# Reading a sorted edge list inside the first projection's stage, and the node rows during the sort

## The chip, the cores and the metric

The kernel is written in Bass for Trainium2 and runs on one core. The metric is device microseconds (us) of one execution: the median of 3 runs. The core has TensorE (PE), VectorE (DVE), ScalarE (ACT), GpSimd (POOL) and SyncE (SP), each with its own instruction stream, and 16 DMA engines that all streams share. Order between engines is made by semaphores alone.

## The reference

Four layers on 3125 nodes of 256 numbers with 50000 edges, each added to its input: a two-layer graph attention network, a top-two expert network that is gated by another graph attention, a relation attention over the first edge list, and a network of eight dense experts. What concerns the change is the start of the first layer:

```python
o = argsort(dst, stable=True); src, dst = src[o], dst[o]        # in the inputs: the list comes in order
h = layernorm(x) @ W1                                            # reshaped to 8 heads of 32
s, d = (h * att_src).sum(-1), (h * att_dst).sum(-1)
e = leaky_relu(s[src] + d[dst])                                  # self loops are added to the list
alpha = softmax of e over the edges with one dst
out = segment_sum(h[src] * alpha, dst) + b
```

## The kernel before, in words

**Stages.** `gnn_ffn_program` runs stages one after the other. Each stage is an `nc.Block()`: five instruction streams that start together and meet in a barrier at the end. After some of them `clear_semaphores` (L3249 to L3260) runs `all_engine_barrier` once for each run of neighbouring semaphore numbers that have come free.

**The sort (L137, `sort_edges`).** Edges are laid out as 416 chunks of 128 lanes, each chunk holding edges of one tile of 128 target nodes. The list of this kernel is already in order, so the short way is taken: VectorE counts the edges of each tile, GpSimd gathers two windows for each chunk, VectorE shifts them into place and SyncE stores the records (source, lane, target, type; 16 bytes each) to the DRAM tensor `g1_meta` (L420) and waits until they have landed.

**Loading the sorted list (L619, `load_sorted`), a stage of its own.** SyncE loads the records back as 104 partitions by 4 by 128 (`raw`), and for each chunk the target of the edge before and behind it (`edge`, 4 bytes each). VectorE turns them into: `vals` (source, lane, "last edge of its target"), which TensorE transposes into the columns `g.src`, `g.lane`, `g.block_last`; bf16 copies of lane and type (`small`); `resets`; four masks and two rows of links, made with two scans; and the row `g.slot_of`. SyncE stores small, resets, masks and links to DRAM in that order and waits for all nine stores (`kept`). The links are stored 4 bytes at a time.

**Loading the node rows (L1470, `load_x`), the next stage.** VectorE clears the last tile, SyncE loads `xs` (3125 rows of 1 KB) and waits.

**The first projection (L1528, `turn_and_project`, called by `graph_attention` under the name `c1_h`).** VectorE computes the statistics of the 25 tiles (`row_statistics`), normalizes tiles in groups of four (`normalize(i)`, L1599), and after the first group multiplies the attention vectors into the weights (`fold`). TensorE turns a group (`turn(i)`, eight transposes into `psX`, four banks taken in turn) two groups ahead of its projection (`project(i)`). ScalarE copies the turned rows out of PSUM and then the projected ones. SyncE issues its DMAs in one order: the 4 `loads` (weights, attention vectors, bias), the 24 `later_loads` (16 loads of masks and 8 of links, each of a fourth of the heads, read from what `load_sorted` stored), then for each of the seven groups, once its rows are out (`taken`), two stores into `table` in DRAM: 1 KB and 32 bytes of each row. The stage ends when all have landed. The next stages split the node scores (L2657) and then start the first convolution's gathers from `table` (L2449).

```python
for t0, w in groups if tables else ():
    sp.wait_ge(taken, (t0 + w) * each)
    for out, lo, hi, table in tables:
        sp.dma_start(table...[:, t0:t0 + w, lo:hi], out[:, t0:t0 + w, 0:hi - lo], ...).then_inc(sent, 16)
```

Of the kernel before, what the change touches and what calls it, by code (L numbers as in the profile page):

```python
# [6 lines left out]
F32 = mybir.dt.float32  # L7
BF16 = mybir.dt.bfloat16
# [128 lines left out]
def sort_edges(nc, c, g, dst_d, src_d, type_d, meta, packed_d=None):  # L137
# [11 lines left out]
    with ExitStack() as s:  # L149
# [69 lines left out]
        loaded = sem("loaded")  # L219
        dve = sem("dve")  # L220
# [12 lines left out]
        with nc.Block() as block:  # L233
# [385 lines left out]
def load_sorted(nc, c, g, meta):  # L619
# [3 lines left out]
    CP, nm = g.cp, g.name  # L623
    with ExitStack() as s:
        raw = s.enter_context(nc.sbuf_tensor(f"{nm}_raw", [CP, 4, P, FIELDS], I32))
        edge = s.enter_context(nc.sbuf_tensor(f"{nm}_edge", [CP, 4, 2], I32))
        vals = s.enter_context(nc.sbuf_tensor(f"{nm}_vals", [CP, 4, 4, P], F32))
        key = s.enter_context(nc.sbuf_tensor(f"{nm}_key", [CP, 4, P + 2], F32))
        small = s.enter_context(nc.sbuf_tensor(f"{nm}_small", [CP, 2, 4, P], BF16))
        same = s.enter_context(nc.sbuf_tensor(f"{nm}_same", [CP, 2, 4, P], F32))  # L630
        inner = s.enter_context(nc.sbuf_tensor(f"{nm}_inner", [CP, 2, 4, P], F32))
        outer = s.enter_context(nc.sbuf_tensor(f"{nm}_outer", [CP, 2, 4, P], F32))
        joined = s.enter_context(nc.sbuf_tensor(f"{nm}_joined", [CP, 2, 4, P], F32))
        masks = s.enter_context(nc.sbuf_tensor(f"{nm}_masks", [CP, 4, 4, P], BF16))
        links = s.enter_context(nc.sbuf_tensor(f"{nm}_links", [CP, 2, 4], F32))
        place = s.enter_context(nc.sbuf_tensor(f"{nm}_in_block", [CP, 2, 4], F32))
        place_int = s.enter_context(nc.sbuf_tensor(f"{nm}_in_block_int", [CP, 4], I32))
        tile_row = s.enter_context(nc.sbuf_tensor(f"{nm}_tile_row", [1, 2, g.chunks], F32))
        slot_row = s.enter_context(nc.sbuf_tensor(f"{nm}_slot_row", [1, g.blocks], F32))
        masked = s.enter_context(nc.semaphore(f"{nm}_meta_masked"))  # L640
        reset_ready = s.enter_context(nc.semaphore(f"{nm}_meta_reset_ready"))
        resets = s.enter_context(nc.sbuf_tensor(f"{nm}_resets", [CP, 2, 4, P], F32))
        narrowed = s.enter_context(nc.semaphore(f"{nm}_meta_narrowed"))
        kept = s.enter_context(nc.semaphore(f"{nm}_meta_kept"))
        named = [(0, g.lane_rows)] + ([(1, g.type_rows)] if g.type_rows is not None else [])
        psB = s.enter_context(nc.psum_tensor(f"{nm}_psB", [P, 4, 512], F32))
        loaded = s.enter_context(nc.semaphore(f"{nm}_meta_loaded"))
        dve = s.enter_context(nc.semaphore(f"{nm}_meta_dve"))
        ready = s.enter_context(nc.semaphore(f"{nm}_meta_vals"))
        turned = s.enter_context(nc.semaphore(f"{nm}_meta_turned"))  # L650
        with nc.Block() as block:
            @block.sync
            def _(sp):
                rows = g.chunks * P
                sp.dma_start(raw[:, :, :, :].rearrange("p g l f -> p g (l f)"),
                             meta[1:1 + rows, :].rearrange("(g p l) f -> p g (l f)", g=4, l=P)).then_inc(loaded, 16)

                before = meta[0:rows, :].rearrange("(g p l) f -> p g l f", g=4, l=P)[:, :, 0, 2:3]
                after = meta[2:2 + rows, :].rearrange("(g p l) f -> p g l f", g=4, l=P)[:, :, P - 1, 2:3]
                sp.dma_start(edge[:, :, 0:1], before, allow_slow_non_contiguous=True).then_inc(loaded, 16)  # L660
                sp.dma_start(edge[:, :, 1:2], after, allow_slow_non_contiguous=True).then_inc(loaded, 16)
                sp.wait_ge(narrowed, len(named))
                for k, rows_d in named:
                    sp.dma_start(rows_d.rearrange("(g p) l -> p g l", g=4), small[:, k, :, :]).then_inc(kept, 16)
                if g.reset_rows is not None:
                    sp.wait_ge(reset_ready, 2)
                    sp.dma_start(g.reset_rows, resets[:, :, :, :]).then_inc(kept, 16)
                sp.wait_ge(masked, 1)
                for n in range(4):
                    sp.dma_start(g.mask_rows[n].rearrange("(g p) l -> p g l", g=4), masks[:, n, :, :]).then_inc(kept, 16)  # L670
                for n in range(2):
                    sp.dma_start(g.link_rows[n].rearrange("(g p) -> p g", g=4), links[:, n, :],
                                 allow_slow_non_contiguous=True).then_inc(kept, 16)
                sp.wait_ge(kept, 16 * (len(named) + 6 + (g.reset_rows is not None)))

            @block.vector
            def _(v):
                step = Steps(nc, v, dve)
                v.wait_ge(loaded, 48)
                for k in range(2):  # L680
                    nc.vector.tensor_copy(vals[:, k, :, :], raw[:, :, :, k]).then_inc(ready, 1)
                for k, _ in named:
                    nc.vector.tensor_copy(small[:, k, :, :], raw[:, :, :, (1, 3)[k]]).then_inc(narrowed, 1)
                nc.vector.tensor_copy(key[:, :, 0:1], edge[:, :, 0:1])
                nc.vector.tensor_copy(key[:, :, P + 1:P + 2], edge[:, :, 1:2])
                step.link(nc.vector.tensor_copy(key[:, :, 1:P + 1], raw[:, :, :, 2]))
                for q in range(4):
                    step.mark(nc.vector.tensor_scalar(place[:, 0, q:q + 1], c.number[0:CP, :], float(q * CP), None, ALU.add))
                for n in range(2):
                    step.mark(nc.vector.tensor_tensor(same[:, n, :, :], key[:, :, 1:P + 1], key[:, :, 2 * n:2 * n + P],  # L690
                                                      ALU.is_equal))
                step.mark(nc.vector.memset(outer[:, :, :, :], 0.0))
                v.wait_ge(dve, step.n)
                for n in range(2 if g.reset_rows is not None else 0):
                    nc.vector.tensor_scalar(resets[:, n, :, :], same[:, n, :, :], -NEG, NEG, ALU.mult,
                                            ALU.add).then_inc(reset_ready, 1)
                step.link(nc.vector.tensor_copy(place_int[:, :], place[:, 0, :]))
                step.link(nc.vector.tensor_scalar(place_int[:, :], place_int[:, :], g.block - 1, None, ALU.bitwise_and))
                step.mark(nc.vector.tensor_scalar(place[:, 0, :], place_int[:, :], 0, None, ALU.is_gt))
                step.mark(nc.vector.tensor_scalar(place[:, 1, :], place_int[:, :], g.block - 1, None, ALU.is_lt))  # L700
                v.wait_ge(dve, step.n)
                ends = ((0, 0), (1, P - 1))
                for n, edge_lane in ends:
                    step.mark(nc.vector.tensor_tensor(same[:, n, :, edge_lane], same[:, n, :, edge_lane], place[:, n, :],
                                                      ALU.mult))
                v.wait_ge(dve, step.n)
                nc.vector.tensor_scalar(vals[:, 3, :, :], same[:, 1, :, :], -1.0, 1.0, ALU.mult, ALU.add).then_inc(ready, 1)
                step.link(nc.vector.tensor_copy(inner[:, :, :, :], same[:, :, :, :]))
                for n, edge_lane in ends:
                    step.mark(nc.vector.memset(inner[:, n, :, edge_lane:edge_lane + 1], 0.0))  # L710
                    step.mark(nc.vector.tensor_copy(outer[:, n, :, edge_lane:edge_lane + 1],
                                                    same[:, n, :, edge_lane:edge_lane + 1]))
                v.wait_ge(dve, step.n)
# [2594 lines left out]
```

## Time and profile before

| | us |
|---|---|
| median of 3 runs | 3827.27 (3822.75 to 3832.05) |
| profiled execution, its own time | 3825.09 |
| its span, first to last instruction | 3823.3 |
| PE, DVE, ACT, POOL busy | 2525.3, 2382.4, 1119.0, 1826.4 |
| mean granted TensorE clock | 0.784 of 2.4 GHz |

The span is the time from the first to the last instruction on the core. No engine is busy all the time; each stage has its own limit. Times of instructions below are counted from the span's start. A name such as `SPq` is an engine's own instruction queue: for SyncE the issue of DMAs.

### The profile page before, as it was taken

How to read it: one execution, taken by the hardware profiler on the slowest of the kernel's cores; microseconds unless marked ns; L12 is line 12 of the kernel's file. 1: busy time of each engine (PE TensorE's matmuls, PEld its weight loads, DVE VectorE, ACT ScalarE, POOL GpSimd, SP SyncE). 2: the span in 40 equal slices, each digit the busy share in tenths (PEclk: the TensorE clock that was granted, in tenths of full speed). 3: DMA queues.
4: the chain of work that ended last, by engine and by line, in shares of the span. 5: the costliest groups of instructions: out<-in, count | busy, mean ns of one | idle time of the engine just before them, and what ended most of it. 6: DMA issues, size and time to landing. Idle time of an engine off the chain costs nothing. (4 is left out here: it accounts for less than half of the span.)

```text
span 3823.3 us, 48476 instructions
## 1 busy us (share of the span) xinstructions
PE 2525.3 (66%) x11025; PEld 1608.1 (42%) x11026; DVE 2382.4 (62%) x6409; ACT 1119.0 (29%) x2852; POOL 1826.4 (48%) x1895
## 2 busy tenths in 40 slices
PE   0346566533665651799976748888827853899998
PEld 0224344322443330566654523333315642655556
DVE  4457778757776658244436578888869998333323
ACT  0224334313554550355531100000004530232233
POOL 1077777336777753477710037777718962000000
PEclk9968778766887775699977855555559986799999
DMA  1455555314445542322321149999946740200000
GB/s 42 117 134 130 130 133 131 65 39 132 131 126 121 136 93 65 56 34 34 58 31 44 61 162 350 346 345 338 352 106 197 222 138 30 56 1 0 0 0 34
DMA packets 360104, 451.31 MB, mean 118 GB/s; under 512 B 97169, under 2 KB 299943, under 8 KB 359807
## 3 DMA queue, kind: packets, MB, share of 16 engines
q0 software_dynamic: 82944, 223.79, 22.3%
q1 hardware_dynamic: 253694, 205.13, 18.2%
q10 hardware_dynamic: 23296, 20.46, 1.8%
q8 instruction: 66, 1.08, 0.1%
q14 instruction: 104, 0.84, 0.1%
HBM read 370.35 MB, written 78.88 MB: 117 GB/s over the span
## 5 line engine op out<-in xcount | busy, mean ns | idle before, releaser
L2449 POOL DMA_INDIRECT c_a_rows<-table,g_src_col x832 | 808.6, 972 | 379.6 <-issue 236.4
L1049 POOL DMA_INDIRECT r_a_rows<-table,r_a_slot x416 | 395.3, 950 | 460.9 <-DVE r_a_slot L970 328.6
L2556 PE MATMUL c_a_psA<-c_a_rows,c_a_onehot 128*128 128x273 f32 (+1 forms) x1664 | 522.2, 451 | 86.2 <-ACT c_a_rows L2491 62.0
L1078 PE MATMUL r_a_psE<-r_query_parts,r_a_onehotT 128*128 x1248 | 341.9, 412 | 144.1 <-DVE r_store L1014 98.2
L2338 DVE TENSOR_TENSOR c_agg<-c_agg,c_a_psA 128x273 f32 (+1 forms) x832 | 355.7, 427 | 104.1 <-PE c_a_psA L2556 69.9
L2556 PEld LDWEIGHTS c_a_psA<-c_a_rows,c_a_onehot 128*128 128x128 f32 x1664 | 324.3, 215 | 207.0 <-ACT c_a_rows L2491 107.5
L2481 ACT ACTIVATE c_a_onehot<-iota,g_lane_col 128x128 f32<-128x128 f32 x832 | 265.7, 390 | 293.9 <-PE c_a_psA L2556 280.2
L2449 POOL DMA_INDIRECT t_a_rows<-table,g_src_col x288 | 272.7, 947 | 149.2 <-issue 84.1
L3126 DVE SCALAR_TENSOR_TENSOR xs<-l_e_psY,l_gate,xs 128x256 f32 (+1 forms) x200 | 83.5, 477 | 345.9 <-PE l_e_psY L3066 345.6
L1361 POOL TENSOR_TENSOR r_c_rows<-r_c_rows,r_store 128x256 f32<-128x256 f32 x312 | 233.9, 779 | 104.2 <-DMA r_c_rows<-spill 102.2
L3087 ACT ACTIVATE l_e_hidden<-l_e_psH,l_bias,l_scale 128x512 f32<-128x512 f32 (+1 forms) x224 | 162.8, 732 | 359.8 <-PE l_e_psH L3054 359.4
L1427 PE MATMUL r_c_psA<-r_c_rows,r_c_onehot 128*128 128x261 f32 x832 | 212.9, 399 | 62.5 <-DVE r_c_onehot L1438 28.1
L1078 PEld LDWEIGHTS r_a_psE<-r_query_parts,r_a_onehotT 128*128 128x128 bf16 x1248 | 121.5, 120 | 212.5 <-issue 159.5
L1427 PEld LDWEIGHTS r_c_psA<-r_c_rows,r_c_onehot 128*128 128x128 f32 x832 | 151.6, 192 | 123.6 <-DVE r_agg L1451 74.8
L3054 PE MATMUL l_e_psH<-l_xT,l_w 128*128 (+2 forms) x448 | 182.8, 553 | 7.9 <-PEq L3200 7.8
L3054 PE MATMUL l_e_psH<-l_e_hidden,l_w 128*128 128x512 f32 (+1 forms) x448 | 181.1, 547 | 0.0
L3066 PE MATMUL l_e_psY<-l_wo,l_e_hidden 128*128 128x256 f32 x800 | 180.7, 379 | 0.0
L1303 ACT ACTIVATE r_b_val<-r_b_ps 104x512 f32<-104x512 f32 x4 | 2.4, 597 | 602.0 <-PE r_b_ps L1263 602.0
L2328 DVE TENSOR_TENSOR c_a_rows<-c_a_rows 128x256 f32<-128x256 f32 x416 | 170.3, 420 | 3.4 <-ACT c_a_rows L2514 3.4
L2538 PE MATMUL c_a_psE<-c_node_parts,c_a_onehotT 128*128 x832 | 95.9, 187 | 111.2 <-DVE c_a_onehotT L2316 108.8
L3066 PEld LDWEIGHTS l_e_psY<-l_wo,l_e_hidden 128*128 128x128 f32 x800 | 151.4, 190 | 38.3 <-issue 10.3
L1451 DVE TENSOR_TENSOR r_agg<-r_agg,r_c_psA 128x261 f32 x416 | 156.8, 420 | 12.7 <-PE r_c_psA L1427 10.3
(607 smaller groups left out, 4516.1 us busy)
## 6 DMA issues: line engine op xcount, KB each, us to landing
spill<-r_a_rows SPq DMA_DIRECT2D x104, 512.0 KB
r_c_rows<-spill SPq DMA_DIRECT2D x104, 512.0 KB, 4.7
c_a_lanes<-g_lane_rows SPq DMA_DIRECT2D x208, 128.0 KB, 3.3
c_a_rows<-table,g_src_col POOLq DMA_INDIRECT x832
r_a_lanes<-g_lane_rows ACTq DMA_DIRECT2D x104, 128.0 KB
t_a_lanes<-g_lane_rows SPq DMA_DIRECT2D x72, 128.0 KB
r_a_kinds<-g_type_rows ACTq DMA_DIRECT2D x104, 64.0 KB
r_a_rows<-table,r_a_slot POOLq DMA_INDIRECT x416
```

The costliest lines, as they stand in the source:

```text
L1049: nc.gpsimd.indirect_dma_start(out=rows[:, b, k, :], out_offset=None, in_=table[:, :], in_offset=bass.IndirectOffsetOnAxis(ap=slot[:, b, k ...
L1078: last = nc.tensor.matmul(psE[:, h, n, i * NV:(i + 1) * NV], onehotT[:, h, k, :], nodes_flat[:, bass.ds(tiles[k] * (PARTS * NV) + part * N ...
L1361: last = nc.gpsimd.tensor_tensor(per_head, per_head, store_flat[:, bass.ds((q * K + k) * W, heads)].unsqueeze(2) .broadcast_to([P, heads, ...
L1427: nc.tensor.matmul(ps[:, (K * b + k) % BANKS, 0:AW], onehot[:, b, k, :], weighted, start=True, stop=True).then_inc(summed, 1)
L2328: nc.vector.tensor_tensor(per_head, per_head, mine[:, width:width + H].unsqueeze(2) .broadcast_to([P, H, width // H]), ALU.mult).then_inc( ...
L2338: nc.vector.tensor_tensor(place, place, psA[:, n % BANKS, 0:RW], ALU.add).then_inc(added, 1)
L2449: nc.gpsimd.indirect_dma_start(out=rows[:, q % RQ, k, 0:width + H], out_offset=None, in_=table[:, :], in_offset=bass.IndirectOffsetOnAxis( ...
L2481: nc.scalar.activation(onehot[:, q % RING, k, :], c.iota[:, :], ACT.Abs, bias=g.lane[:, chunk:chunk + 1], scale=-1.0).then_inc(measured, 1)
L2556: nc.tensor.matmul(psA[:, n % BANKS, 0:RW], onehot[:, q % RING, k, :], rows[:, q % RQ, k, :], start=True, stop=True).then_inc(summed, 1)
L3054: last = nc.tensor.matmul(psA[:, banks[layer] + m, 0:tiles * P], weights[:, e, k, m * P:(m + 1) * P], src, start=(k == 0), stop=(k == inpu ...
L3066: last = nc.tensor.matmul(psB[:, e % 2, t // 2, (t % 2) * D:(t % 2 + 1) * D], bufs[-1][:, e % 2, k, t * P:(t + 1) * P], last_w[:, e, k, :] ...
L3087: nc.scalar.activation(bufs[layer][:, e % 2, m, 0:tiles * P], psA[:, banks[layer] + m, 0:tiles * P], func, bias=bias[:, e, m:m + 1], scale ...
```

## The change

1. `load_x` goes. `xs` is allocated before the sort; VectorE clears its last tile as the sort's first instruction, and ScalarE issues the two loads (`load_rows`) in the sort's first block, once the sort's own input loads have landed. The wait for them stands ahead of the row statistics of `c1_h`.
2. `load_sorted` goes. Its work becomes the class `LoadBeside`, which `turn_and_project` of `c1_h` runs as a second task on three streams.
3. On SyncE the stage begins with the three loads of the list (`fetch`), then the 4 `loads`, then `keep`: wait for the masks, store masks, links, lane and type rows and resets, and wait until all nine have landed. Only then come the `later_loads` and the stores into `table`.
4. On VectorE the work is cut into steps, each ended by a `yield`. One step follows each tile of the first normalized group, two follow each later tile, until the step that yields `True`; the rest runs after the last normalized tile.
5. On TensorE the transposes of the first column stand ahead of `turn(0)`, those of the other two behind the last projection. The three columns share one PSUM bank, so `psX` has three banks in this call instead of four.

```diff
-def load_sorted(nc, c, g, meta): ...
+class LoadBeside:
+    def vector(self, v):
+        for q in range(4):
+            step.mark(nc.vector.tensor_scalar(place[:, 0, q:q + 1], c.number[0:CP, :], float(q * CP), None, ALU.add))
+        step.mark(nc.vector.memset(outer[:, :, :, :], 0.0))
+        yield
...
+        v.wait_ge(self.loaded, 48)
+        nc.vector.tensor_copy(self.columns[:, 0, :, :], raw[:, :, :, 0]).then_inc(self.column_ready, 1)
+        yield
...
+        v.wait_ge(self.chain, step.n)
+        v.sem_inc(self.masked, 1)
+        for k in range(2):
+            nc.vector.tensor_copy(self.small[:, k, :, :], raw[:, :, :, (1, 3)[k]]).then_inc(self.narrowed, 1)
+            yield
+        v.wait_ge(self.column_turned, 1)
+        step.mark(nc.vector.tensor_copy(g.src[:, :], self.ps[:, 0:4 * CP]))
+        step.mark(nc.vector.tensor_copy(self.columns[:, 1, :, :], raw[:, :, :, 1]))
+        yield
...
+        step.mark(nc.vector.tensor_tensor(tile_row[:, 1, :], tile_row[:, 1, :], tile_row[:, 0, :], ALU.mult))
+        yield True
+        v.wait_ge(self.column_turned, 2)
+        step.link(nc.vector.tensor_copy(g.lane[:, :], self.ps[:, 0:4 * CP]))
+        v.sem_inc(self.column_ready, 1)
+        yield
...
+        v.wait_ge(self.column_turned, 3)
+        step.link(nc.vector.tensor_copy(g.block_last[:, :], self.ps[:, 0:4 * CP]))
+
+    def tensor(self, pe):
+        for k in range(3):
+            pe.wait_ge(self.column_ready, k + 1)
+            for q in range(4):
+                last = self.nc.tensor.transpose(self.ps[:, q * CP:(q + 1) * CP], self.columns[:, k, q, :],
+                                                self.c.ident[0:CP, 0:CP])
+            last.then_inc(self.column_turned, 1)
+            yield
+
+    def fetch(self, sp):
+        sp.dma_start(self.raw..., meta...).then_inc(self.loaded, 16)
+        sp.dma_start(self.edge[:, :, 0:1], before, ...).then_inc(self.loaded, 16)
+        sp.dma_start(self.edge[:, :, 1:2], after, ...).then_inc(self.loaded, 16)
+
+    def keep(self, sp):
+        sp.wait_ge(self.masked, 1)
+        for n in range(4):
+            sp.dma_start(g.mask_rows[n]..., self.masks[:, n, :, :]).then_inc(self.kept, 16)
+        for n in range(2):
+            sp.dma_start(g.link_rows[n]..., self.links[:, n, :], ...).then_inc(self.kept, 16)
+        sp.wait_ge(self.narrowed, 2)
+        for k, rows_d in ((0, g.lane_rows), (1, g.type_rows)):
+            sp.dma_start(rows_d..., self.small[:, k, :, :]).then_inc(self.kept, 16)
+        sp.wait_ge(self.reset_ready, 2)
+        sp.dma_start(g.reset_rows, self.resets[:, :, :, :]).then_inc(self.kept, 16)
+        sp.wait_ge(self.kept, 16 * 9)
@@ sort_edges
+                nc.vector.memset(xs[:, NT - 1, :], 0.0).then_inc(blank, 1)
+            @block.scalar
+            def _(act):
+                act.wait_ge(loaded, 16 * (2 + (type_d is not None) + 2 * short_way))
+                act.wait_ge(blank, 1)
+                load_rows(act, xs, x_d, c.x_loaded)
@@ turn_and_project, stream of SyncE
+                if load_beside is not None:
+                    load_beside.fetch(sp)
                 for dst, source in loads: ...
+                if load_beside is not None:
+                    load_beside.keep(sp)
                 for dst, source in later_loads: ...
@@ stream of VectorE, in normalize(i), behind each tile
+                        for _ in range(1 if i == 0 else 2):
+                            if not held:
+                                held.extend([True] if next(load_steps, True) else [])
...
+                        v.wait_ge(c.x_loaded, 32)
                     row_statistics(nc, v, step, x, stats, moments, rstd, asked, rooted)
@@ stream of TensorE
+                load_steps = load_beside.tensor(pe) if load_beside is not None else iter(())
+                next(load_steps, None)
                 turn(0)
                 turn(1)
...
+                for _ in load_steps:
+                    pass
@@ gnn_ffn_program
-            load_sorted(nc, c, g1, meta)
         clear_semaphores(nc)
-        load_x(nc, w["x"], xs)
```

## Rows read from the trace of the kernel before

**Rows 1.** Windows, two stretches: from, to, length, busy time (instructions) by engine, clock, DMA share, GB/s.
```profile
85.40:129.90 44.50, 2.61 (x12) 1.97 (x12) 16.82 (x49) 0.05 (x1) 0.00 (x0) 1.00 0.43 115
129.90:180.70 50.80, 31.57 (x150) 26.35 (x150) 22.24 (x89) 19.91 (x66) 0.00 (x0) 1.00 0.56 115
```
**Rows 2.** Timeline, 78 to 131 us: start, length, engine, line, tiles, count [idle before].
```profile
78.92 0.32 SPq L420 DMA_DIRECT2D g_meta<-g_records  x1
...
85.46 0.31 SPq L655 DMA_DIRECT2D g_raw<-g_meta  x1
...
93.08 1.16 DVE L681 CAST g_vals<-g_raw 104x512 f32<-104x512 int32 x2 [14.24 <-DMA g_edge<-g_meta]
...
105.67 1.84 SPq L670 DMA_DIRECT2D g_mask_rows<-g_masks  x4
...
107.55 1.01 SPq L672 DMA_DIRECT2D g_link_rows<-g_links  x2
...
116.73 0.27 DVE L1478 MEMSET xs<- 128x256 f32 x1 [6.25 <-PEq L3260]
...
129.88 8.26 DVE L1519 BATCH_NORM_STATS2 c_h_stats<-xs 128x6 f32<-128x256 f32 x25 [12.89 <-PEq L1474]
```
**Rows 3.** Waits of SyncE's queue, 78 to 182 us: us in total, times, longest.
```profile
SPq L651 <- DMA g_link_rows<-g_links: 6.2, 1, 6.2
...
SPq L444 <- DMA g_meta<-g_records: 5.8, 1, 5.8
...
SPq L1590 <- DMA table<-c_node_ends: 1.7, 1, 1.7
```
**Rows 4.** Timeline of VectorE in the stage c1_h.
```profile
141.73 1.38 DVE L1599 TENSOR_SCALAR c_h_normed<-xs,c_h_moments,c_h_rstd 128x256 f32<-128x256 f32 x4
143.03 1.43 DVE L2641 TENSOR_TENSOR c_prod<-c_weights,c_att 128x256 f32<-128x256 f32 x4
...
146.04 6.88 DVE L1599 TENSOR_SCALAR c_h_normed<-xs,c_h_moments,c_h_rstd 128x256 f32<-128x256 f32 x21 [0.15 <-DVE c_weights L2645]
```
**Rows 5.** Groups by line, 85.4 to 116 us: busy us, mean ns | idle before.
```profile
L683 DVE CAST g_small<-g_raw 104x512 bf16<-104x512 int32 x2 | 1.2, 630 | 0.0
L681 DVE CAST g_vals<-g_raw 104x512 f32<-104x512 int32 x2 | 1.2, 621 | 14.2 <-DMA g_edge<-g_meta 14.2
L692 DVE MEMSET g_outer<- 104x1024 f32 x1 | 0.9, 912 | 0.2 <-issue 0.2
...
L707 DVE TENSOR_SCALAR g_vals<-g_same 104x512 f32<-104x512 f32 x1 | 0.4, 427 | 0.0
```
**Rows 6.** Timeline of SyncE's queue in c1_h: later loads, last table stores.
```profile
131.74 9.66 SPq L1579 DMA_DIRECT2D c_masks<-g_mask_rows  x16
141.44 3.97 SPq L1579 DMA_DIRECT2D c_links<-g_link_rows  x8
...
172.79 0.36 SPq L1583 DMA_DIRECT2D table<-xs  x1
173.20 0.51 SPq L1583 DMA_DIRECT2D table<-c_node_ends  x1
...
178.47 0.46 SPq L1583 DMA_DIRECT2D table<-c_node_ends  x1
```
**Rows 7.** Windows: an idle sort, the load of x, one pair of table stores.
```profile
14.20:27.00 12.80, 0.00 (x0) 0.00 (x0) 12.45 (x40) 0.00 (x0) 0.00 (x0) 1.00 0.03 13
117.00:129.80 12.80, 0.00 (x0) 0.00 (x0) 0.00 (x0) 0.00 (x0) 0.00 (x0) 1.00 0.75 250
172.80:176.60 3.80, 3.80 (x18) 3.17 (x17) 0.00 (x0) 2.09 (x10) 0.00 (x0) 1.00 0.47 142
```
**Rows 8.** Timeline of TensorE and ScalarE: column transposes; turn(1), project(0), later ones; last row.
```profile
100.75 0.96 PE L749 MATMUL g_psB<-ident,g_vals 104*128 104x104 f32 x4 [5.36 <-DVE g_vals L707]
...
147.47 1.97 PE L1641 MATMUL c_h_psX<-ident,c_h_normed 128*128 128x128 f32 x8 [2.34 <-DVE c_h_normed L1599]
149.24 4.87 PE L1653 MATMUL c_h_psP<-c_weights,c_xT 128*128 128x272 f32 x16
...
163.02 1.04 PE L1641 MATMUL c_h_psX<-ident,c_h_normed 128*128 128x128 f32 x8
...
177.39 0.18 ACT L1689 ACTIVATE c_node_ends<-c_h_psP 128x16 f32<-128x16 f32 x1
```
**Rows 9.** Windows: 40 us of the first convolution's main loop.
```profile
340.00:380.00 40.00, 24.02 (x99) 15.40 (x97) 30.51 (x88) 14.82 (x40) 30.55 (x32) 0.79 0.51 131
```

More of the change, by code:

```diff
@@ L616, in _ @@
                     either(sp, mybir.EngineType.SP, sync_windows, lambda sp: sp.sem_inc(skipped, 1))
[L619 to L713, printed above, removed]
-                for n in range(2):
-                    a = (slice(None), slice(None, None, -1)) if n else (slice(None), slice(None))
-                    flat = [t[:, n, :, :].rearrange("p g l -> p (g l)")[a] for t in (joined, inner, outer)]
-                    step.mark(nc.vector.tensor_tensor_scan(flat[0], flat[1], flat[2], 0.0, ALU.mult, ALU.add))
-                v.wait_ge(dve, step.n)
-                for n, edge_lane in ends:
-                    step.mark(nc.vector.tensor_scalar(masks[:, n, :, :], same[:, n, :, :], -NEG, NEG, ALU.mult, ALU.add))
-                    step.mark(nc.vector.tensor_scalar(masks[:, 2 + n, :, :], joined[:, n, :, :], -NEG, NEG, ALU.mult,
-                                                      ALU.add))
-                    step.mark(nc.vector.tensor_scalar(links[:, n, :], joined[:, n, :, P - 1 - edge_lane], -NEG, NEG,
-                                                      ALU.mult, ALU.add))
-                v.wait_ge(dve, step.n)
-                v.sem_inc(masked, 1)
-                in_blocks = [1, g.blocks, g.block]
-                by_block = [tile_row[:, n, :].rearrange("p (b c) -> p b c", c=g.block) for n in range(2)]
-                step.mark(nc.vector.tensor_scalar(slot_row[:, :], c.iota[0:1, 0:g.blocks], float(NT - 1), None, ALU.add))
-                step.mark(nc.vector.tensor_copy(g.first_tile[:, :], g.tile_of[:, g.block::g.block]))
-                step.link(nc.vector.tensor_copy(tile_row[:, 0, :], g.tile_of[:, :]))
-                step.link(nc.vector.tensor_tensor(by_block[1], by_block[0],
-                                                  by_block[0][:, :, 0:1].broadcast_to(in_blocks), ALU.is_equal))
-                step.link(nc.vector.memset(by_block[1][:, 0, :], 0.0))
-                step.link(nc.vector.tensor_tensor(by_block[0], slot_row[:, :].unsqueeze(2).broadcast_to(in_blocks),
-                                                  by_block[0], ALU.subtract))
-                step.link(nc.vector.tensor_tensor(tile_row[:, 1, :], tile_row[:, 1, :], tile_row[:, 0, :], ALU.mult))
-                step.link(nc.vector.tensor_tensor(g.slot_of[:, :], tile_row[:, 1, :], g.tile_of[:, :], ALU.add))
-                v.wait_ge(turned, 3)
-                nc.vector.tensor_copy(g.block_last[:, :], psB[:, 3, 0:4 * CP])
-                nc.vector.tensor_copy(g.src[:, :], psB[:, 0, 0:4 * CP])
-                nc.vector.tensor_copy(g.lane[:, :], psB[:, 1, 0:4 * CP])
-            @block.tensor
-            def _(pe):
-                for n, k in enumerate((0, 1, 3)):
-                    pe.wait_ge(ready, n + 1)
-                    for q in range(4):
-                        last = nc.tensor.transpose(psB[:, k, q * CP:(q + 1) * CP], vals[:, k, q, :],
-                                                   c.ident[0:CP, 0:CP])
-                    last.then_inc(turned, 1)
@@ L1594, in _ @@
                 step = Steps(nc, v, dve)
+                load_steps, held = load_beside.vector(v) if load_beside is not None else iter(()), []
                 def normalize(i):
@@ L1668, in _ @@
                         turn(i + 2)
+                for _ in load_steps:
+                    pass
             @block.scalar
```

169 lines of the change are left out of this document (142 added, 27 removed).

## The prediction

> **What bounds the kernel now.** I read the page first (busy shares, slices), then the timeline of the first 185 us, since the change touches nothing behind them, then SyncE's own waits, and last windows for the DMA engines. The page shows no single bound: each stage has its own. The stretch from 85.4 to 129.9 us is the one to look at: in 44.5 us VectorE works 16.8, TensorE 2.6, ScalarE and GpSimd nothing [rows 1]. It is a chain of landings: the records are loaded back (85.46 to 93.08), VectorE works on them to 105.67, SyncE stores and waits for the links' landing, semaphores are cleared, `xs` is loaded, and at 129.88 the statistics start [rows 2]. The stage c1_h behind it (129.9 to 180.7) has TensorE busy 31.6 and VectorE 22.2 of 50.8 us [rows 1], so VectorE has room for a second task. The gathers behind it are paced by GpSimd (32 gathers a window of 40 us, 30.55 busy, the same count in every such window) [rows 9]; they start when the stages before end, so what the start gains or loses passes through one to one.
>
> I count in c1_h from the statistics' start (before: 129.88) and call that t.
>
> **Part 1: what goes.** The sort's store is issued at 78.92 + 0.32 and SyncE waits 5.8 us, to 85.04 [rows 2, 3]. Before, the statistics start at 129.88. After, a semaphore clearing and a new stage lie between. What these cost shows behind the list's stage: SyncE's wait for the links ends at 107.55 + 1.01 + 6.2 = 114.76, the next stage's first instruction starts at 116.73 [rows 2, 3]: 2.0 us. So c1_h starts at 87.0, and 129.88 - 87.0 = 42.9 us go. The change shifts semaphore numbers, so one run more or less of them may have to be cleared; I put 0.5 us either way on that.
>
> **Part 2: the node rows during the sort.** The load took from 117.0 to 129.8 at a DMA share of 0.75 [rows 7]. It is now issued at about 14.3, behind the sort's input loads. From 14.2 to 27.0 the DMA share is 0.03 and VectorE works 12.45 of 12.8 us [rows 7]: the load is hidden by VectorE's counting, and has until 87 to land. ScalarE has nothing else in that stretch, so nothing is queued behind its wait. If that cover failed (the load slowing VectorE's reads or a refill of code), it could cost at most its own 12.8 us; I take 0 and keep 2 for the range. The memset of `xs` moves ahead of the sort's first instructions: its row is 0.27 us [rows 2], and the second load of the successors waits for a later memset on the same stream, so 0.2 us are lost. Sum so far: -42.7.
>
> **Part 3: when the masks are ready.** SyncE's stream is now serial: list, weights, wait for `masked`, nine stores, wait for them, 24 loads, 14 table stores. So VectorE's time to `masked` counts. To the first normalized tile: 141.73 - 129.88 = 11.85 [rows 2, 4]. The list's work took from 93.08 to the masks' first store at 105.67, 12.6 us [rows 2]; of this the two bf16 casts (1.07 from start to start), the lane column (0.54) and the last-edge column (0.34) now come later (their durations: 630, 621 and 427 ns, overlapping a little [rows 5]), which leaves 10.6. Twelve tiles come before `masked`: 12 x 6.88/21 = 3.9. The fold takes 146.04 - 143.03 = 3.0 [rows 4]. Sum: t = 11.85 + 10.6 + 3.9 + 3.0 = 29.4. The list itself landed 7.6 us after its first load [rows 2], long before VectorE reaches it at t = 18, and the weights, issued 1.4 us later than now, are wanted at t = 15 instead of 13.2; both are hidden by the statistics. VectorE's waits on its own chain were all in the 12.6 us already; with tiles between them they can only shrink, by perhaps 1 us.
>
> **Part 4: the stores and their landing.** Masks and links take 107.55 + 1.01 - 105.67 = 2.9 us to issue, and the links land 6.2 us after [rows 2, 3]: t = 29.4 + 2.9 + 6.2 = 38.5. Lane, type and reset rows (624 KB) are issued in these 6.2 us. The lower end is 38.5, if their bytes run inside the links' wait; the upper is that they come behind it: the sort's 832 KB landed in 5.8 [rows 3], so 624 KB would add at most some 3 us. I take 38.6. By the Trainium skill (DMA: Bandwidth & Descriptors, "Queues, rings and completion order") a semaphore increment lands only after every earlier write of that DMA engine; by it the last three stores could not be reported before the links, which leaves the sum at 38.5. The same page ("Anatomy of one DMA") gives about 2 us as the fixed cost of a DMA, most of it the write's receipt; by that figure, as an estimate, the wait would end at t = 34.3 and the forecast be 4 us lower. The trace disagrees: 6.2 us passed for two stores of 1.6 KB [rows 3], and the sum goes by the trace.
>
> **Part 5: the later loads.** They take 145.41 - 131.74 = 13.7 us of SyncE's queue [rows 6]. Before they were hidden (the first table store had to wait for the first group's rows); now they stand between `kept` and the table: t = 38.6 + 13.7 = 52.3.
>
> **Part 6: the table stores.** Before, they were issued as the groups came out and the last landed at 178.93 + 1.7 = 180.6, t = 50.75 [rows 3, 6]. After, six of seven groups' rows are out when SyncE gets to them, so they go back to back. One pair takes 0.92 us to issue [rows 6], but 0.47 x 3.8 = 1.79 us of all DMA engines, of whole packets [rows 7]. 6.25 pairs (the last group has one tile of four) at 1.75 are 10.9 us; with 1.0 from issue to the first byte and 0.75 from the last byte to the semaphore (the 1.7 of [rows 3] less the transfer) that is 12.7, so the last lands at t = 65.0. The other bound is the issue: 6 x 0.92 + 1.3 + 1.7 = 8.5, t = 60.8. I take 65.0, as the DMA engines' time is the longer of the two. The stage gets longer by 65.0 - 50.75 = 14.2 us.
>
> **Sum.** -42.7 + 14.2 = -28.5 us. On the profiled execution (3825.1, a span of 3823.3 and 1.8 around it) that gives 3796.6; the median of the runs is 2.2 higher, 3827.3, and from it I forecast 3798.8, as 3799.
>
> **Part 7: the compute chain beside it, hidden by SyncE.** The first column's transposes stand ahead of `turn(0)` and wait for VectorE's fifth step. t: first group 11.85 + 1.3, its four steps 1.9 (the memset is 0.91 of it [rows 5]), fold 3.0, a tile 0.33 and a cast 0.54 = 18.9; transposes 0.96 and `turn(0)` 1.97 [rows 8] to 21.9. `turn(1)` needs the second group: 18.05 + 4 x 0.33 + 3.4 for steps 5 to 10 = 22.8, and `project(0)` starts at 24.6, before at 149.24 (t = 19.4): 5.2 later. Groups follow at 4.54 us; the third group of tiles is ready in time (29.3 for a want at 29.4), the fourth, with eight steps of about 5 us among its tiles, about 1.9 late. Later groups have only tiles left. So the last rows are out 7.1 later than now (177.57, t = 47.7 [rows 8]): t = 54.8, before SyncE would ask for them at about 57.8 even in the issue-bound case. VectorE's remaining columns end near t = 57.5. With three `psX` banks each turn still finds its bank: the copies it waits for are those the projection before has waited for. If SyncE's queue were free, this chain would set the end: -42.7 + 7.1 = -35.6.
>
> **Rivals.**
> *A. SyncE's queue isn't last; VectorE's steps are.* For it: table stores could slip in if the later loads were issued faster than before. Against: nothing shortens the order in which SyncE issues, and 13.7 + 6.2 + 2.9 us are all measured. Time: 3827.3 - 35.6 = 3791.7. Chance 0.12.
> *B. The chain on SyncE is longer than its rows.* The 624 KB come behind the links (+3), the masks' loads, which ran at a share above 1 beside nothing else, meet them, and table stores read and write at 2 us a pair (+1.5); the load of x costs the sort 2. Time: 3798.8 + 7 = 3806. Chance 0.17.
> *C. Slower than before: the granted clock of the first convolution.* In its main loop TensorE is busy 24.0 of 40 us at a clock of 0.79 [rows 9], a mix of the two levels. If its earlier start, or the other rhythm of work before it, left the clock at 1.2 GHz (0.50) there, the same work would be 24.0 x 0.79/0.50 = 38 of 40 us, and with its waits for VectorE it would replace GpSimd as what paces the loop; the loop (185 to about 720 us) would have to grow by 28.5 of 535 us, 5.3%, before the whole is slower, and at 10% the time would be 3799 + 53 = 3852. Against: the loop's clock is set by its own pauses, and those before its start (all of the sort) did not keep it low. Chance 0.03.
> *D. The change doesn't do what it says:* the x load isn't hidden but delays c1_h. It has 60 us more than it needs. Chance 0.01, 3812.
>
> **How the numbers follow.** The forecast has 0.67: SyncE's chain with its bounds, 3794 (issue-bound table) to 3803. A 0.12, B 0.17, C 0.03, D 0.01. The range takes in A and most of B, and the spread of the runs (9 us among three): 3789 to 3810. About 0.2% (7.7 us) is what a measurement of this kernel can tell from no change. Faster needs less than 3819.6: all of the forecast, A, B and D, less 0.03 for what I have overlooked: 0.94. Slower 0.04, same 0.02.
>
> **What would show it.** The statistics start at 87 (within 1). No DMA of x in c1_h, and the sort's last store still issued within 0.5 us of 78.9 + 0.2. The first mask store at t = 29 to 30 (116 to 117). A wait of SyncE for the links or resets of 5 to 8 us, then 24 loads in 13 to 14 us. The table stores in one run with the DMA engines at a share near 1 from about t = 53 to 64, and the next stage at about 87 + 65.6 = 152.6, now 181.2. TensorE's last projection must end before that run does: if the chain's last step is a projection, A is right. If the gathers of the first convolution aren't spaced as now, C. I'm wrong if SyncE's wait is under 4 us or over 10, or if the table stores take the issue's 8.5 us.

## The result, and the profile after

The changed kernel takes 3798.38 us, the median of 4 runs (3791.24 to 3803.26); the kernel before took 3826.79 beside it, the median of 4. The ratio is 0.9925 (95% interval 0.991 to 0.994). The forecast was 3799. A second comparison, 6 runs against 11, gave 0.9929 (0.9914 to 0.9945).

The runs of one kernel spread over 9 to 17 us here, so the comparison of totals can't judge single terms. The time, from the span's start, at which GpSimd issues the first gather of the first convolution can: everything that was changed lies ahead of it. From there the 832 gathers of both convolutions (416 each, with a projection between) take 1220.2 to 1223.2 us in all twelve profiles of this study. Two profiles of the changed kernel have their first gather at 158.7 and 158.0, so a difference under 0.7 us says nothing. The view of the gathers' tile (least, median and greatest ns of one, then the first's start and the last's end) has for before, and then for after:
```profile
L2449 POOL DMA_INDIRECT c_a_rows<-table,g_src_col x832: 942/946/1645, 184.9 to 1406.7; - x167
```
```profile
L2505 POOL DMA_INDIRECT c_a_rows<-table,g_src_col x832: 942/946/1647, 158.7 to 1381.5; - x167
```
The first gather comes 26.2 us earlier and the last one 25.2. The medians differ by 28.4 us; what is over 26 is less than the runs' spread. The two profiled executions differ by less: their spans are 3823.3 and 3801.1 us, 22.2 apart. After leads by 30.7 us at the last gather of the next attention (`t_a_rows`, 1926.1 and 1895.4), where another clock level adds some 5 us (last section), and loses 8.5 us behind it, where nothing was changed; no run shows what decides that.

Lines chosen from the timeline of after, in order of time (start, us, engine and line; the times of SyncE, SPq, are issue alone), answer to [rows 2, 4, 6, 8]:
```profile
14.91 7.07 ACTq L1520 DMA_DIRECT2D xs<-in_x  x1
...
79.16 0.32 SPq L429 DMA_DIRECT2D g_meta<-g_records  x1
87.09 8.26 DVE L1555 BATCH_NORM_STATS2 c_h_stats<-xs 128x6 f32<-128x256 f32 x25 [8.02 <-PEq L3317]
110.95 5.98 PE L1705 MATMUL c_h_psP<-c_weights,c_xT 128*128 128x272 f32 x16
115.55 1.95 SPq L795 DMA_DIRECT2D g_mask_rows<-c_h_load_masks  x4
117.54 1.08 SPq L797 DMA_DIRECT2D g_link_rows<-c_h_load_links  x2
119.65 0.52 SPq L803 DMA_DIRECT2D g_reset_rows<-c_h_load_resets  x1
127.32 8.06 SPq L1622 DMA_DIRECT2D c_masks<-g_mask_rows  x16
135.43 2.99 SPq L1622 DMA_DIRECT2D c_links<-g_link_rows  x8
138.46 0.39 SPq L1626 DMA_DIRECT2D table<-xs  x1
140.26 0.18 ACT L1745 ACTIVATE c_node_ends<-c_h_psP 128x16 f32<-128x16 f32 x1
145.54 0.62 SPq L1626 DMA_DIRECT2D table<-xs  x1
146.21 1.16 SPq L1626 DMA_DIRECT2D table<-c_node_ends  x1
147.41 0.61 SPq L1626 DMA_DIRECT2D table<-xs  x1
150.32 0.43 SPq L1626 DMA_DIRECT2D table<-c_node_ends  x1
155.03 0.37 DVE L2719 TENSOR_TENSOR c_own<-c_node_ends 128x200 f32<-128x200 f32 x1 [12.78 <-PEq L1612]
```
Four of SyncE's waits in after (total, times, longest), which answer to [rows 3]:
```profile
SPq L795 <- DVEq L731: 24.6, 1, 24.6
SPq L1622 <- DMA g_reset_rows<-c_h_load_resets: 7.1, 1, 7.1
SPq L453 <- DMA g_meta<-g_records: 5.8, 1, 5.8
SPq L1633 <- DMA table<-c_node_ends: 3.7, 1, 3.7
```
And windows of after (length, busy us and count of PE, PEld, DVE, ACT, POOL, then granted clock, DMA share, GB/s), which answer to [rows 7, 9]:
```profile
14.40:27.00 12.60, 0.00 (x0) 0.00 (x0) 12.23 (x38) 0.00 (x0) 0.00 (x0) 1.00 0.79 263
127.30:138.40 11.10, 11.10 (x55) 9.31 (x54) 0.00 (x0) 6.55 (x26) 0.00 (x0) 1.00 1.15 153
147.40:149.30 1.90, 0.00 (x0) 0.00 (x0) 0.00 (x0) 0.00 (x0) 0.00 (x0) 0.50 1.13 284
340.00:380.00 40.00, 24.22 (x100) 15.71 (x99) 30.89 (x89) 15.28 (x40) 30.55 (x32) 0.80 0.50 131
```
Read together: the node rows move while VectorE counts. The statistics start at 87.09. VectorE has the masks ready at 115.5; SyncE has waited 24.6 us for them. From then on SyncE's queue sets the end. It issues nine stores, waits 7.1 us for them, issues 24 loads without a pause and 14 table stores with none to speak of, and waits 3.7 us for the last. ScalarE has finished the last row at 140.44, before SyncE asks for it. While the table stores run, the DMA engines are at a share of 1.13. (The share adds up the times of all packets; it passes 1 where an engine has more than one under way.)

### The profile page after: what moved, and what is told of

Its sections match the earlier page's. It is cut to its first block and busy times, and to the rows that moved or that the text cites. A ratio compares the mean times of both kernels' runs of the same rounds, so it can differ in the third digit from the quotient of the medians.

```text
span 3801.1 us, 48491 instructions
## 1 busy us (share of the span) xinstructions
PE 2515.3 (66%) x11025; PEld 1601.4 (42%) x11026; DVE 2379.4 (63%) x6409; ACT 1117.8 (29%) x2852; POOL 1827.5 (48%) x1895
## 5 line engine op out<-in xcount | busy, mean ns | idle before, releaser
L3144 ACT ACTIVATE l_e_hidden<-l_e_psH,l_bias,l_scale 128x512 f32<-128x512 f32 (+1 forms) x224 | 162.7, 731 | 359.4 <-PE l_e_psH L3111 359.0
L1504 DVE TENSOR_TENSOR r_agg<-r_agg,r_c_psA 128x261 f32 x416 | 158.7, 421 | 14.7 <-PE r_c_psA L1480 11.8
```

What stands on the lines that cost most here:

```text
L3144: nc.scalar.activation(bufs[layer][:, e % 2, m, 0:tiles * P], psA[:, banks[layer] + m, 0:tiles * P], func, bias=bias[:, e, m:m + 1], scale ...
```

## The experiments

All the experiments are judged by the first gather (before 184.9, after 158.7). Totals are given where a kernel had several runs: e1 to e8 had one run each, and single runs of before itself gave 3811.03 and 3826.63 beside them.

### The two parts alone

`e1_x_only` is the kernel before with nothing but the move of the x load into the sort. `e2_list_only` is the changed kernel with the x load put back in a stage of its own.
```diff
  # e1, from before
+ @block.scalar (sort_edges): load_rows(act, xs, x_d, c.x_loaded)
- load_x(nc, w["x"], xs)
+ v.wait_ge(c.x_loaded, 32)      # c1_h, ahead of the statistics
  # e2, from after
- load_rows(act, xs, x_d, c.x_loaded)
+ load_x(nc, w["x"], xs)         # between the sort and c1_h
```


> The kernel before with one part of the change alone: the node rows are loaded during the sort, the list keeps its own stage. Measured by the first gather of the first convolution (before 184.93, after the change 158.72). My theory: the load's stage goes and costs the sort 0.2 us, so the statistics start at 117.0 instead of 129.9 and the first gather at 172.0. Rival (the load isn't free beside the sort: it holds up VectorE or the gathers of the windows): the sort's last store comes more than 1 us later than 78.9, and the first gather after 173.

> The changed kernel with the node rows loaded in their own stage again, so only the list's work is moved. My theory: the two parts add. The load's stage costs 13.1 us again, the first gather is at 158.7 + 13.1 = 171.8, so moving the list's work alone is worth 184.9 - 171.8 = 13.1 us of the 31.3 us that its stage took (85.5 to 116.7), since SyncE's chain in the projection's stage gives the rest back. Rival (the list's work is worth most of its stage): the first gather before 160.

The same view of the gathers, for e1 and for e2:
```profile
L2460 POOL DMA_INDIRECT c_a_rows<-table,g_src_col x832: 942/949/1645, 171.7 to 1394.9; - x167
```
```profile
L2511 POOL DMA_INDIRECT c_a_rows<-table,g_src_col x832: 942/946/1646, 171.4 to 1391.6; - x167
```
I had put them at 172.0 and 171.8. The x load brings 13.2 us and the list's part 13.5: together 26.7, where the whole change brings 26.2. The parts add within what two profiles of one kernel differ by, so neither waits for the other, and the load is hidden whole: it cost 12.8 us of transfer plus its stage's ends. In e2 SyncE's waits for the stores and for the table are 6.6 and 3.8 us, nearly those of after (7.1 and 3.7), so the x load has no part in their being other than forecast.

### Why nine stores take 11.8 us instead of 9.2

`e3_links_first` issues the two link stores ahead of the four mask stores. `e7_links_flat` writes each link row as one run of 1664 bytes instead of in 4-byte pieces. The run is read from one partition, so its values are not the links: e7 leaves that part of the computation out.
```diff
  # e3
+ for n in range(2): sp.dma_start(g.link_rows[n]..., self.links[:, n, :])
  for n in range(4): sp.dma_start(g.mask_rows[n]..., self.masks[:, n, :, :])
- for n in range(2): sp.dma_start(g.link_rows[n]..., self.links[:, n, :])
  # e7
- sp.dma_start(g.link_rows[n].rearrange("(g p) -> p g", g=4), self.links[:, n, :])
+ sp.dma_start(g.link_rows[n].rearrange("(a n) -> a n", a=1),
+              self.joined[0:1, n, :, :].rearrange("p g l -> p (g l)")[:, 0:g.chunks])
```


> The changed kernel with the two stores of 4-byte links ahead of the four stores of masks; nothing else. SyncE's wait for the nine stores was 7.1 us after the last issue. Theory 1 (the links' 4-byte writes are slow to complete, whatever stands behind them): they now have 4 us more before the wait, which falls to 2.5 to 4 us, and the first gather comes 3 to 4.5 us earlier, at 154.2 to 155.7. Theory 2 (the wait belongs to the bytes or to the last store, the resets): the wait stays at 6.5 to 7.5 and the first gather at 158.2 to 159.

> The changed kernel with the two rows of links stored as one run of 1664 bytes each instead of 416 of 4 bytes (their values are then not the links; that part of the computation is left out). Theory 1 (the 4-byte writes keep the DMA engines occupied at almost no bytes for 4 to 6 us, and what is issued behind them waits): SyncE's wait for the nine stores falls from 7.1 to 2 to 3 us and the first gather comes 4 to 5.5 us earlier, at 153.2 to 154.7. Theory 2 (the wait is that of any store of this size to DRAM): the wait stays above 6 us.

SyncE's wait and the last store's issue in e3:
```profile
SPq L1622 <- DMA g_reset_rows<-c_h_load_resets: 3.3, 1, 3.3
...
119.81 3.57 SPq L803 DMA_DIRECT2D g_reset_rows<-c_h_load_resets  x1
```
The wait is shorter, but the issue of one store took 3.57 us instead of 0.52. From the first mask or link store to the end of the wait are 126.66 - 115.71 = 10.95 us (after: 127.32 - 115.55 = 11.77). The first gather is at 158.1, which is inside what the changed kernel itself shows (158.0 and 158.7). Neither theory holds as it was stated: the time stays, and only changes its name from wait to issue. The windows of the DMA engines in after show where it is:
```profile
121.00:122.00 1.00, 1.00 (x9) 0.74 (x8) 1.00 (x4) 0.51 (x4) 0.00 (x0) 1.00 0.56 6
122.00:123.00 1.00, 1.00 (x8) 0.88 (x7) 1.00 (x5) 1.00 (x2) 0.00 (x0) 1.00 0.31 6
123.00:124.00 1.00, 1.00 (x6) 0.84 (x5) 1.00 (x5) 0.53 (x3) 0.00 (x0) 1.00 0.82 34
124.00:125.00 1.00, 1.00 (x6) 0.81 (x6) 0.65 (x3) 0.46 (x2) 0.00 (x0) 1.00 0.38 38
125.00:126.00 1.00, 1.00 (x6) 0.80 (x5) 0.00 (x0) 0.46 (x2) 0.00 (x0) 1.00 0.67 205
```
and in e3:
```profile
120.00:121.00 1.00, 0.75 (x4) 0.28 (x2) 0.94 (x3) 0.54 (x3) 0.00 (x0) 1.00 0.87 7
121.00:122.00 1.00, 0.53 (x5) 0.53 (x6) 1.00 (x4) 0.24 (x2) 0.00 (x0) 1.00 0.93 20
...
124.00:125.00 1.00, 1.00 (x6) 0.83 (x5) 0.82 (x3) 0.46 (x2) 0.00 (x0) 1.00 1.03 290
```
In after the engines are partly busy for four microseconds (121 to 125) and move 6 to 38 GB/s; in e3 they are nearly fully busy from 119 to 123 and move 7 to 55. I take these for the link stores' 4-byte writes, 832 of them. Large stores issued behind them wait, and then move at 205 to 290 GB/s. In e7 the same microseconds, and its wait:
```profile
120.00:121.00 1.00, 1.00 (x6) 0.83 (x5) 0.94 (x4) 0.53 (x3) 0.00 (x0) 1.00 0.93 230
121.00:122.00 1.00, 0.85 (x6) 0.44 (x5) 1.00 (x4) 0.46 (x2) 0.00 (x0) 1.00 0.75 205
...
SPq L1622 <- DMA g_reset_rows<-c_h_load_resets: 2.9, 1, 2.9
```
The wait falls from 7.1 us (6.7 in the changed kernel's second profile) to 2.9, and the first gather comes at 154.5, 3.5 to 4.2 earlier. So some 4 of the 7 us of the stores' landing are the price of the small writes; the 2.9 that are left are those of the other stores. (e7 also reads the link rows from one partition instead of 104; no run parts the two.) The Trainium skill (DMA: Bandwidth & Descriptors, "Back-pressure in remote DMA") says of transfers between cores that stalled writes also stall the other queues of their engine. Here SyncE issued all the stores, on one queue and to DRAM, so no run shows what another queue would feel; what they show is that 624 KB of large stores had to wait behind 3.3 KB.

### What the table's small stores cost

`e8_ends_doubled` stores each group's 32-byte half rows a third time, to a tensor of its own.
```diff
  for out, lo, hi, table in tables: sp.dma_start(table...[:, t0:t0 + w, lo:hi], out...)
+ sp.dma_start(extra...[:, t0:t0 + w, lo:hi], out[:, t0:t0 + w, 0:hi - lo])
```


> The changed kernel with a further store of 32 bytes a row (to another tensor in DRAM) beside each of the seven pairs of table stores: the small half of the pair is doubled. Theory 1 (the table stores are bound by the DMA engines, and 512 writes of 32 bytes cost them some 0.5 us, the rest of a pair of 1.85 us over the 1.3 us of its 512 KB): the run of stores gets 3 to 4 us longer and the first gather comes at 161.7 to 162.7. Theory 2 (a pair's time is that of the 512 KB alone, or of SyncE's issue): within 1 us of 158.7.

The first gather came at 161.2, 2.5 us later than in after (3.2 than in its second profile), for 6.25 further stores of 512 writes: 0.4 to 0.5 us each. The run of stores took 18.8 us, from the first issue to the last landing, for 16.0. That is above the rival's 1 us and 0.5 us short of the range that my theory gave (161.7 to 162.7). In after, a pair of 512 KB and 16 KB comes every 1.8 to 1.9 us ((147.41 + 0.61) - (145.54 + 0.62) = 1.86, three such steps alike), which is the 284 GB/s of the window above. By e8, as an estimate, about a fifth of that time is the small half, with 3% of the bytes.

### Order and rhythm in the stage

`e4_table_ahead2` issues the table stores of the first two groups into the wait for the nine stores, ahead of the 24 loads. `e6_steps_first` lets VectorE do sixteen of the list's steps behind the first tile of the second group, instead of two behind each.
```diff
  # e4
- load_beside.keep(sp)           # with its wait for the nine stores
- for dst, source in later_loads: sp.dma_start(dst, source, ...)
+ load_beside.keep(sp)           # without it
  for k, (t0, w) in enumerate(groups):
+     if k == 2:
+         load_beside.wait_kept(sp)
+         for dst, source in later_loads: sp.dma_start(dst, source, ...)
  # e6
- for _ in range(1 if i == 0 else 2):
+ for _ in range(1 if i == 0 else 16 if t0 == 4 and t == t0 else 2):
```


> The changed kernel with the first two groups' four table stores ahead of the wait for the nine stores and of the 24 later loads; the other five groups behind them. Theory of the forecast (SyncE's order sets the end; the DMA engines are idle during the wait): two pairs at 1.85 us leave the end of the chain and fill the wait, and the first gather comes 3 to 5 us earlier, at 153.7 to 155.7. Rival A (TensorE's and VectorE's chain or the engines' total work sets the end): 158 to 159.

> The changed kernel with 16 of the list's steps behind the first tile of the second group (two before), so that the masks are ready with 7 or 8 tiles fewer ahead of them and TensorE's second group and first projection come some 6 us later. Forecast's theory (SyncE's chain from the masks on sets the end, TensorE's chain has 11 us to spare): the first mask store 2.3 to 2.7 us earlier (113), the first gather 2 to 3 us earlier, at 155.9 to 156.7. Rival A (TensorE's chain sets the end): the first gather 5 to 6 us later, at 164.

In e4 the first gather is at 155.8, 2.9 us earlier, 0.1 short of what I expected: SyncE's wait fell from 7.1 to 1.9, but the loads behind it took 13.3 us to issue instead of 11.1. In e6:
```profile
113.96 1.95 SPq L795 DMA_DIRECT2D g_mask_rows<-c_h_load_masks  x4
...
SPq L1626 <- ACT c_node_ends L1745: 4.0, 4, 1.6
...
156.66 0.97 POOL L2505 DMA_INDIRECT c_a_rows<-table,g_src_col  x1 [97.88 <-POOLq L2714]
```
The masks are stored 1.6 us earlier (I wanted 2.3 to 2.7) and the first gather comes 2.0 earlier, inside what I had put down. TensorE's second group starts 9.0 us later (118.2 for 109.2, I had said some 6), and SyncE now waits 4.0 us for ScalarE's rows: the compute chain and SyncE's chain are level in this version, so the 11 us to spare that I had given the compute chain were too many. The rival, a first gather at 164, is out.

### Taking the later loads out

If SyncE's queue ends the stage, the 24 loads of masks and links need not stand in it: the gathers don't want them, only the convolution's first scan does. `e9_late_tables` has SyncE issue them in the convolution's stage, behind its first eight lane loads; `e10_late_slow` does the same with one list step a tile instead of two. Both ran beside the changed kernel, five or six times each.
```diff
  # c1_h
- later_loads = more_loads + tables.loads()
+ later_loads = more_loads; load_beside.wait_kept(sp) at the stage's end
  # the convolution, SyncE
+ if q == 8:
+     for dst, source in tables.loads(): sp.dma_start(dst, source).then_inc(tables.late, 16)
  # VectorE, ahead of the first scan
+ v.wait_ge(tables.late, 16 * len(tables.loads()))
  # e10 as well
- for _ in range(1 if i == 0 else 2):
+ for _ in range(1):
```


> The changed kernel again, beside two versions that go further. Both theories: 0.992 to 0.994 of before, some 26 us less, the first gather at 158.7.

> The changed kernel with the 24 later loads (masks and links) taken out of the projection's stage: SyncE issues them in the first convolution's stage, behind its first eight loads of lanes, and VectorE waits for them ahead of its first scan. Forecast's theory (SyncE's chain set the end of the stage; without the 24 loads TensorE's and ScalarE's chain does, as in rival A): the table stores go out as the groups come, the first gather is at 147 to 149, and the whole is 9 to 11 us less than the changed kernel. Rival (given back: the loads only move and hold up the lanes, the gathers or the first scan in the convolution): the first gather at 148, but the last gather of the first convolution no more than 3 us earlier than in the changed kernel.

> As e9, with one of the list's steps behind each tile instead of two from the second group on. If TensorE's chain now sets the end and VectorE's steps hold it up: the second and fourth group of tiles come 1.5 to 3 us earlier and the first gather 1.5 to 3 us before that of e9. Rival (what is late now is something else, the stores or the columns left over): within 0.7 us of e9, or later.

The gathers and the first scan of e9, and SyncE's issues (the last table store, and the loads in their new place):
```profile
L2512 POOL DMA_INDIRECT c_a_rows<-table,g_src_col x832: 942/946/1973, 147.8 to 1370.3; - x167
...
L2403 DVE TENSOR_TENSOR_SCAN c_a_fwd<-c_masks,c_a_psZ x39: 394/407/422, 193.3 to 1380.3; 128x128 f32<-128x128 bf16 x26, 32x128 f32<-32x128 bf16 x13
...
141.43 0.46 SPq L1628 DMA_DIRECT2D table<-c_node_ends  x1
...
160.59 15.84 SPq L2525 DMA_DIRECT2D c_masks<-g_mask_rows  x16
176.47 5.91 SPq L2525 DMA_DIRECT2D c_links<-g_link_rows  x8
...
SPq L1628 <- ACT c_node_ends L1749: 11.8, 6, 3.6
```
The first gather is 10.2 us earlier than in the changed kernel beside it (10.9 than in after), the last one of the first convolution 10.7 (680.6 for 691.3) and the last of both 10.6: the loads cost nothing where they now stand, although beside the gathers they take 21.8 us to issue instead of 11.1. The rival, under 3 us at the last gather, is out. The last table store is issued 8.9 us earlier, right behind ScalarE's last row, and SyncE waits 11.8 us for ScalarE in all: the compute chain is the bound now.

| kernel | first gather | last gather | us, median (runs) | ratio to before |
|---|---|---|---|---|
| before | 184.9 | 1406.7 | 3819.84 (11) | |
| after_again | 158.0 | 1380.9 | 3793.32 (6) | 0.9929 (0.9914 to 0.9945) |
| e9 | 147.8 | 1370.3 | 3781.91 (5) | 0.9897 (0.9878 to 0.9915) |
| e10 | 145.8 | 1368.4 | 3785.52 (6) | 0.9913 (0.9898 to 0.9928) |

(The gathers of before are those of its first profile.) Of the versions that compute everything e9 is the fastest by its median, 11.4 us below the changed kernel beside it (I had put down 9 to 11); its runs (3773.47 to 3784.91) all lie below the changed kernel's (3787.55 to 3803.21). e10 starts its gathers 2.0 us earlier still, as expected, but its total (3780.35 to 3789.09) can't be told from e9's. ScalarE's last row is out 3.3 us earlier there (137.3 for 140.5); the last store lands 3.0 us after its issue instead of 1.7.

## Why the prediction was right

The mechanism was right: SyncE's chain sets the end, in the order that was written down, with the compute chain hidden beside it. Four of its terms were off, by 0.9 to 3.3 us, in part against each other. The steps, with t counted as there from the statistics' start, which is 87.09 in after:

- **What goes (part 1).** 42.9 us were forecast, c1_h at 87.0; it is 87.09. The sort's last store is at 79.16, for 78.9 + 0.2.
- **The node rows (part 2).** They move at a DMA share of 0.79 from 14.4 to 27.0, while VectorE is busy 12.23 of 12.6 us (before 12.45 of 12.8 [rows 7]), and nothing waits for them; the price of 0.2 for the memset is all they cost. e1 shows it alone. Rival D is out.
- **The masks (part 3).** t = 28.5 for 29.4: the 0.9 is within the 1 us allowed for there. The reason given there (VectorE's waits on its own chain shrink) doesn't show: VectorE is idle for 0.48 us of 93.08 to 105.58 in before and for 0.45 of 98.94 to 115.46 in after. What is less is its busy time, and no run shows why.
- **The nine stores (part 4).** From the first mask store to the end of the wait 11.8 us, for 9.2 (t = 40.2 for 38.6). This term was mis-sized for a cause that the runs show: I had let the 624 KB run inside the links' landing, and they ran behind the links' 4-byte writes (e3, e7). The bound of +3 held. What I had called the links' landing, 6.2 us [rows 3], must have been in good part these writes, by e7, which lands all in 2.9; before itself was not run without them. The rule of the Trainium skill that I weighed there (increments come after every earlier write of their engine) fits the trace but says nothing of this price. Its 2 us fixed cost, which that section fits to DMAs issued by GpSimd while these are SyncE's, comes near only for e7.
- **The later loads and the table (parts 5, 6).** The loads took 11.1 us to issue for 13.7, and the table 16.0 for 12.7 (138.46 to 154.45): together 27.1 for 26.4, two errors that nearly cancel. The 13.7 were measured behind the loads of the weights; what the 24 loads take to issue hangs on what else the DMA engines have to do: 11.1 us with nothing ahead (after), 13.3 behind four table stores (e4), 21.8 beside the gathers (e9). For the table, windows of after, between the last load's issue and the last landing:
```profile
138.50:139.25 0.75, 0.75 (x5) 0.63 (x4) 0.00 (x0) 0.29 (x3) 0.00 (x0) 1.00 0.39 41
139.50:151.50 12.00, 1.38 (x10) 0.86 (x9) 1.76 (x3) 0.48 (x3) 0.00 (x0) 0.63 1.09 271
151.50:154.50 3.00, 0.00 (x0) 0.00 (x0) 0.00 (x0) 0.00 (x0) 0.00 (x0) 0.50 0.19 42
```
  The first bytes come 1.0 us after the first issue, as forecast. The bulk then takes 12.0 us for the 10.9 of the 6.25 pairs, and the end 3.0 for 0.75: the last 130 KB (4% of the table) run at 42 GB/s. That slow end, 2.2 us, is the larger part of the table's error, and what causes it stays open; e9, whose last store finds the engines free, has its last landing 1.7 us after its issue. That the DMA engines' time and not the issue bounds the table held: the pairs came every 1.8 to 1.9 us, for 1.75, and the issue-bound case of t = 60.8 is out.
- **The end.** t = 67.4 for 65.0: -0.9 from the masks, +2.6 from the stores, -2.6 from the loads, +3.3 from the table. The next stage starts at 155.03, for 152.6, and the first gather is 26.2 us earlier, for 28.5.
- **The compute chain (part 7).** `project(0)` at t = 23.9 for 24.6, the last row at 53.35 for 54.8. The fourth group's stall, forecast as 1.9 us, was 0.26. The chain was hidden by SyncE, as said: rival A is out. What it would give with SyncE's queue free was put at 35.6 us; e9, which frees the queue of the loads, has its first gather 37.1 us before that of before.
- **Rival B** (SyncE's chain longer than its rows) described the right errors, the stores behind the links and dearer pairs, at 2.3 us in place of 7 (its three terms add to 6.5). **Rival C** is out: the first convolution's window has a clock of 0.80 for 0.79, and its gathers keep their pace.

The agreement of the total within 1 us (3798.4 for 3799) is luck twice over: the four errors of the stage add up to 9.4 us without their signs and to 2.4 with them, and the rest of the program came out 2.2 us better, well within what runs of one kernel differ by.

## What to carry to other kernels

When a stage's time is a chain of landings on one queue, write that queue's instructions down one by one and add them; it gave the stage's end within 2.4 us of 67, though single terms were off by up to 3.3. Look first for what in such a queue the next stage doesn't want yet: moving the 24 loads past the stage (e9) was worth 10 to 11 us, far more than any order within it (none to 2.9). And store tables of single values as whole runs (e7, some 4 us): to issue the small writes first doesn't help (e3). What it costs to lay the values out as a run was not measured.

## What the runs showed of the hardware that I had not expected

**4-byte writes hold the DMA engines.** 832 of them kept the engines at 6 to 38 GB/s for about 4 us and delayed what was issued behind them, whichever order it was in (e3); without them the first gather came 3.5 to 4.2 us earlier (e7).

**Waiting for the DMA engines shows as long issues.** One store's issue is 0.4 to 0.5 us with nothing ahead, about 1.2 among the table stores, 3.57 in e3 and 7.07 us for the load of the node rows, a single DMA, by ScalarE. I take it for a full queue, which no view shows by itself. A shorter wait with a longer issue ahead of it is no gain.

**The same transposes at either clock.** In the stage t_h, TensorE has stood idle for 81 us before its first transpose. The transposes' lines (least, median, greatest ns; first start to last end) in after and in the later run of the same code:
```profile
L1693 PE MATMUL t_h_psX<-ident,f_y x50: 272/273/478, 1503.9 to 1520.2; 128*128 128x128 f32 x50
```
```profile
L1693 PE MATMUL t_h_psX<-ident,f_y x50: 417/421/476, 1502.7 to 1530.4; 128*128 128x128 f32 x50
```
and a window inside them, of the same two in the same order:
```profile
1510.00:1520.00 10.00, 10.00 (x95) 10.00 (x94) 1.64 (x6) 7.70 (x40) 0.00 (x0) 1.00 0.78 173
```
```profile
1510.00:1520.00 10.00, 10.00 (x50) 10.00 (x50) 0.46 (x2) 4.41 (x20) 0.00 (x0) 0.50 0.70 138
```
One execution has the granted clock of 1.00 (2.4 GHz), the other 0.50 (1.2 GHz) with TensorE just as busy. Of the twelve profiles of this study four had the fast transposes and eight the slow. From the last gather of the first convolutions to the first of the next the former took 152.5 to 154.8 us, the latter 159.3 to 161.5. The kernel doesn't decide it: after has been on both sides. Nor does the chip alone: e1 and e2 had the fast ones and e3 and e4 the slow on one chip. So one profile against another can be some 6.5 us apart for this alone, as the means of the two groups are (153.5 and 160.0). What decides it stays open.
